# Mixture of experts unrolled, scan steps set later, inverse denominators spread by TensorE

## The diff under test

*Scan.* Only the slots in two tables change.

```diff
-            steps = [(3, parts_of_x(0)), (5, parts_of_x(1)), (8, tanh_of_z(0)), (9, tanh_of_z(1)), (14, copy_rows),
-                     (19, magnitude(1)), (20, magnitude(0)), (21, decayed_magnitude), (23, log)]
+            steps = [(7, parts_of_x(0)), (9, parts_of_x(1)), (13, tanh_of_z(0)), (14, tanh_of_z(1)), (19, copy_rows),
+                     (23, magnitude(1)), (24, magnitude(0)), (25, decayed_magnitude), (27, log)]
...
-            steps = [(7, make_x), (11, make_gate), (16, low_rows), (23, round_off), (24, log_error), (25, add_error), (26, make_delta)]
+            steps = [(8, make_x), (12, make_gate), (17, low_rows), (24, round_off), (25, log_error), (26, add_error), (27, make_delta)]
```

```diff
+            def combine(t):
+                r, u = t // G, t % G
+                out = flat_ps[:, t // SB % 2, t % SB * P:(t % SB + 1) * P]
...
+                pe.matmul(out, eb[:, u, :], gate_t[:, r % 2, :], start=True, stop=False, skip_group_check=True)
+                pe.wait_ge(quartered, t + 1)
+                for n in range(NE // 4):
+                    mm = pe.matmul(out, quarter[:, t % 2, n, :], k["ident"][:, :], start=False, stop=(n == NE // 4 - 1),
+                                   skip_group_check=True)
+                mm.then_inc(flat, 1)
...
+            for t in range(NT + LAG):
+                r, u = t // G, t % G
+                if u == 1 and r + 1 < GROUPS:
+                    route(r + 1)
+                if t + 2 < NT:
+                    experts(t + 2)
+                if u == 6 and r + 1 < GROUPS:
+                    turn(r + 1)
+                if t >= LAG:
+                    combine(t - LAG)
...
+                pool.tensor_tensor(half[:, t % 2, :, :], scaled[:, t % 2, 0:NE // 2, :], scaled[:, t % 2, NE // 2:NE, :], ALU.add)\
+                    .then_inc(halved, 1)
...
+                dve.tensor_tensor(scaled[:, t % 2, :, :], expert_ps[:, t % 2, :, :].rearrange("p n (e c) -> p (n e) c", e=NE // 2),
+                                  gate[:, r % 2, u, :].unsqueeze(2).to_broadcast([P, NE, P]), ALU.mult).then_inc(weighed, 1)
...
+                dve.tensor_tensor(quarter[:, t % 2, :, :], half[:, t % 2, 0:NE // 4, :], half[:, t % 2, NE // 4:NE // 2, :], ALU.add)\
+                   .then_inc(quartered, 1)
...
+            for t in range(NT + 4):
+                if t < NT:
+                    weigh(t)
+                if 1 <= t <= NT:
+                    quarters(t - 1)
+                if t % G == 3 and t // G + 1 < GROUPS:
+                    choose(t // G + 1)
+                if t >= 4 and (t - 4) % SB == SB - 1:
+                    add((t - 4) // SB)
```

```diff
+            load(0, 0)
             sp.wait_ge(inverted, 1)
             sp.dma_start(wide(inv_dram.ap()), small[:, :, :]).then_inc(inv_stored, 16)
+            load(0, 1)
             sp.wait_ge(inv_stored, 16)
-            for b in range(BATCH):
-                sp.dma_start(inv[:, b, :], bass.AP(tensor=inv_dram, offset=b * NH3 * T, ap=[[T, NH3], [0, D3], [1, T]]))\
-                  .then_inc(inv_loaded[b], 16)
+            sp.dma_start(inv[:, :, :], inv_dram.ap().rearrange("b h t -> h b t")).then_inc(inv_loaded, 16)
+            load(1, 0)
+            load(1, 1)
...
+            pe.wait_ge(inv_loaded, 16)
+            for n in range(NCH + 2):
+                if n < NCH:
+                    need(pe, divided, n - 1)
+                    pe.matmul(inv_ps[:, n % 2, :], heads[:, :], inv[:, n // NSB, at(n)], start=True, stop=True).then_inc(spread, 1)
...
+                    pe.matmul(mix_ps[:, g % 2, :], w_out[:, :], ctx[:, g % 2, :], start=True, stop=True).then_inc(mixed, 1)
...
+                    dve.tensor_tensor(ctx[:, n % 2, :], even[:, n // NSB, at(n)], inv_ps[:, n % 2, :], ALU.mult).then_inc(divided, 1)
```

More of the change, by code:

```diff
@@ L661, in _, with load @@
             sp.dma_start(den_odd[:, :, :], wide(den_dram[1])).then_inc(den_loaded, 16)
-            for b in range(BATCH):
-                sp.dma_start(ctx_out[:, b, :], ctx_dram[0, b]).then_inc(loaded[b], 16)
-                sp.dma_start(ctx_odd[:, b, :], ctx_dram[1, b]).then_inc(loaded[b], 16)
+            def load(b, half):
+                part = slice(half * T // 2, (half + 1) * T // 2)
+                sp.dma_start(even[:, b, part], ctx_dram[0, b][:, part]).then_inc(loaded[b][half], 16)
+                sp.dma_start(odd[:, b, part], ctx_dram[1, b][:, part]).then_inc(loaded[b][half], 16)
@@ L681, in _ @@
         @block.gpsimd
         def _(pool):
[L683 to L688, removed]
+            for g in range(NCH):
+                b, half = g // NSB, g % NSB // (NSB // 2)
+                pool.wait_ge(loaded[b][half], 32)
+                pool.tensor_tensor(even[:, b, at(g)], even[:, b, at(g)], odd[:, b, at(g)], ALU.add).then_inc(summed, 1)
@@ L695, in _ @@
             dve.reciprocal(small[:, :, :], den[:, :, :]).then_inc(inverted, 1)
[L696 to L703, removed]
-                dve.tensor_tensor(x, x, mix_ps[:, g % 2, :], ALU.add).then_inc(added, 1)
+            for n in range(NCH + 2):
+                if n < NCH:
+                    dve.wait_ge(summed, n + 1)
+                    dve.wait_ge(spread, n + 1)
+                    need(dve, mixed, n - 1)
+                    dve.tensor_tensor(ctx[:, n % 2, :], even[:, n // NSB, at(n)], inv_ps[:, n % 2, :], ALU.mult).then_inc(divided, 1)
+                g = n - 2
+                if g >= 0:
+                    dve.wait_ge(mixed, g + 1)
+                    x = X[:, g * CH:(g + 1) * CH]
+                    dve.tensor_tensor(x, x, mix_ps[:, g % 2, :], ALU.add).then_inc(added, 1)
 L2_MAX, L2_EXP, L2_W, L2_LAG = 2, 2, 4, 3
@@ new lines, in add @@
+            def add(n):
+                dve.wait_ge(flat, (n + 1) * SB)
+                x = X[:, n * CH:(n + 1) * CH]
+                dve.tensor_tensor(x, x, flat_ps[:, n % 2, :], ALU.add).then_inc(added, 1)
+            choose(0)
+            for t in range(NT + 4):
[7 more added lines that the diff above has]
+                    add((t - 4) // SB)
```

222 lines of the change are left out of this document (103 added, 119 removed).

## The computation

```python
# layer 1, selective scan: 256 inner channels, 16 states, tokens one after another
delta = softplus(einsum('blr,dr->bld', dt, dt_proj_w) + dt_proj_b)
dA = exp(delta[..., None] * A)
dBu = delta[..., None] * B_ssm[:, :, None, :] * xc[..., None]
h = dA_t * h + dBu_t                     # for each token t
y = einsum('bdn,bn->bd', h, C_t)
# layer 2, mixture of 8 experts, the best 2 by router probability
router_probs = softmax(x @ router_w + router_b, axis=-1)
top_p, top_i = top_k(router_probs, 2)
top_p = top_p / sum(top_p, axis=-1, keepdims=True)
expert_out = einsum('bnd,edc->bnec', x, expert_w) + expert_b
out = einsum('bnk,bnkc->bnc', top_p, take_along_axis(expert_out, top_i[..., None], axis=2))
# layer 3, after the attention of 8 heads of 16 channels
out = einsum('bhqk,bkhd->bqhd', softmax(att), v).reshape(Bt, Tt, Ct)
return out @ w_proj
```

## Where the time went without the edit

| | |
|---|---|
| median of 2 plain runs | 7092.94 us (7085.54 and 7100.34) |
| profiled execution | 7072.52 us, span 7070.7 us |
| mean granted TensorE clock | 0.918 of full |
| busy, share of the span | TensorE 85%, VectorE 73%, ScalarE 51%, GpSimd 25% |
| scan, from the first to the last scan | 929.5 to 2343 us |
| experts, routing to the last add | 3222 to 3511 us |
| heads | 5344 to 5423 us |

### Profiler output for the unedited kernel

The page is one execution under the profiler, slowest core; times in us unless marked ns, Lnnn a source line. Parts: engine busy times, 40 slices in busy tenths (PEclk is TensorE's granted clock), DMA queues, the critical chain, the costliest instruction groups (busy, mean ns, idle before and its releaser), DMA issues. The chain is left out here.

```text
span 7070.7 us, 95113 instructions
## 1 busy us (share of the span) xinstructions
PE 6013.1 (85%) x30519; PEld 3509.4 (50%) x30519; DVE 5171.5 (73%) x9587; ACT 3581.7 (51%) x6312; POOL 1765.6 (25%) x1498
## 2 busy tenths in 40 slices
PE   6989667776777799997769999999993899999998
PEld 4767322222222376663333333333331488888886
DVE  5757667776777665656668888888873378888887
ACT  4868544443444444342026666666662455555554
POOL 1222244443444244451000000000001223333331
PEclk9999888887888899998879999999996999999999
DMA  1000011111111000000020000000005322222221
GB/s 45 2 9 2 14 52 51 48 48 48 48 53 49 14 1 1 1 4 0 2 113 25 24 26 25 21 20 15 25 7 155 71 55 55 55 55 55 55 55 44
DMA packets 152861, 255.53 MB, mean 36 GB/s; under 512 B 41564, under 2 KB 121412, under 8 KB 141156
## 3 DMA queue, kind: packets, MB, share of 16 engines
q1 hardware_dynamic: 152404, 249.91, 13.2%
HBM read 208.62 MB, written 40.70 MB: 35 GB/s over the span
## 5 line engine op out<-in xcount | busy, mean ns | idle before, releaser
L624 DVE TENSOR_REDUCE l3s_part_max<-l3s_max_ps 128x1 f32<-128x512 f32 (+3 forms) x2304 | 1349.9, 641 | 253.8 <-PE l3s_max_ps L546 183.0
L603 ACT ACTIVATE l3s_weights<-l3s_exp_ps 128x1024 f32<-128x1024 f32 (+3 forms) x1152 | 1036.1, 952 | 659.5 <-PE l3s_exp_ps L525 402.6
L1641 ACT ACTIVATE lf_w<-lf_w_ps 128x512 fp32r<-128x512 f32 x1024 | 653.7, 644 | 623.8 <-PE lf_w_ps L1582 600.6
L1674 DVE TENSOR_TENSOR lf_w<-lf_w_ps,lf_w 128x512 fp32r<-128x512 f32 x1024 | 700.3, 685 | 235.2 <-ACT lf_w L1641 234.9
L2436 DVE TENSOR_TENSOR_SCAN ss_h<-ss_decay_ps,ss_state,ss_drive 128x512 f32<-128x512 f32 x512 | 640.0, 1274 | 274.5 <-ACT ss_decay_ps L2331 251.8
L546 PE MATMUL l3s_max_ps<-l3s_k,l3s_q 48*128 48x512 f32 (+3 forms) x2304 | 743.6, 473 | 91.3 <-DVE l3s_part_max L624 35.8
L2375 POOL TENSOR_TENSOR ss_drive<-ss_dx,ss_b_row 128x1024 f32<-128x1024 f32 x256 | 636.2, 2488 | 667.4 <-DVE ss_h L2436 666.7
L1582 PE MATMUL lf_w_ps<-lf_toep,lf_u 128*128 128x512 f32 x3072 | 756.4, 395 | 10.5 <-POOL lf_toep L1564 8.9
L1600 PE MATMUL lf_y_ps<-lf_w,stu_nk 128*128 128x512 f32 x3072 | 741.9, 390 | 0.0
L546 PEld LDWEIGHTS l3s_max_ps<-l3s_k,l3s_q 48*128 48x128 f32 x2304 | 321.9, 189 | 750.2 <-DVE l3s_part_max L624 634.6
L1582 PEld LDWEIGHTS lf_w_ps<-lf_toep,lf_u 128*128 128x128 f32 x3072 | 577.7, 188 | 145.7 <-issue 9.7
(11 more groups left out here) (354 smaller groups left out, 9999.2 us busy)
## 6 DMA issues: line engine op xcount, KB each, us to landing
ss_b_row<-ss_rows_dram SPq DMA_DIRECT2D x68, 1024.0 KB, 4.6
stu_toep_raw<-stu_spectra SPq DMA_DIRECT2D x256, 260.0 KB, 5.0
l_qk<-l3p_part SPq DMA_DIRECT2D x8, 2048.0 KB, 10.7
l3s_q<-l_qk SPq DMA_DIRECT2D x64, 128.0 KB
l3s_k<-l_qk SPq DMA_DIRECT2D x64, 128.0 KB
l_ctx<-l3s_out SPq DMA_DIRECT2D x256, 32.0 KB
stu_u_freq<-sf_u_hat SPq DMA_DIRECT2D x64, 128.0 KB, 2.4
lf_u_raw<-stu_u_freq SPq DMA_DIRECT2D x64, 128.0 KB, 5.5
```

Of the source, the lines that this page charges most:

```text
L603: act.activation(weights[:, e % PW_RING, :, q0:CH], exp_ps[:, e % E_RING, :, q0:CH], ACT.Exp, scale=scale)\
L624: dve.tensor_reduce(part_max[:, u, t, ck:ck + 1], max_ps[:, g % M_RING, 0:width], AX, ALU.max).then_inc(reduced, 1)
L1641: act.activation(w[0][:, G % WB, :, b, :, par], w_of(n), ACT.Copy).then_inc(high, 1)
L1674: dve.tensor_tensor(w[1][:, G % WB, :, b, :, par], w_of(n), w[0][:, G % WB, :, b, :, par].bitcast(F32), ALU.subtract)\
```

## A guess before measuring

Stages follow behind barriers: late decays hold the scan, no engine fills the experts, late inverses hold the heads. Savings 64 + 84 + 25 = 173 us from 7072.52 give 6899.5, with 20.4 for plain runs 6920; range 6800 to 7015.

## Measured

The kernel now needs 1.5% less time.

| | kernel before | changed kernel |
|---|---|---|
| median of the runs | 7092.94 us (2 runs) | 6984.02 us (6982.89 and 6985.15) |
| ratio, 95% interval | | 0.9849 (0.982 to 0.9878) |
| profiled execution's span | 7070.7 us | 6981.1 us |

What follows compares the result with a forecast made beforehand.

Steps and rivals of the forecast that it cites:

- C: Scan: VectorE's weighing of state 2 newly waits for C, spread behind x(1) on TensorE; 4.8 us a pair of chunks.
- make_x: Scan: moved to slot 8, it meets a GpSimd drive and waits 1.25 us, twice a pair of chunks, 2.5.
- drive 15: Scan: GpSimd's last drive comes late behind the later make_delta; VectorE waits 1.4 us in a pair's even chunk.
- The rival without new waits: Scan: old waits go and hardly any replace them, 190 us saved there, 299 in all, 6794; chance 0.14.
- the one without gain: Scan: VectorE's waits on its own later partners take all the gain; 109 us saved in all, 6984; chance 0.17.
- the 90% that was to show it: Experts, sign of being right: stage near 205 us with TensorE above 90% busy at the upper level.
- the bound of 3.5 us a tile: Experts: upper bound of TensorE's time per tile, expected 2.9; at 3.5 the stage saves 53 us.
- TensorE has two tiles' experts and sums in hand, and stands some 1.3 us: Experts: while VectorE works out the next round's gates, TensorE idles only 1.3 us a round; stage 205 us for 289.
- The third rival's port: Experts: GpSimd takes the port ahead of each quarter sum, VectorE 3.33 us a tile, 61 us saved; whole rival's chance 0.11.
- 32 products of 0.91, 29 us: Heads: TensorE's spreads and mixes once the inverses land, within a stage saving of 25 us.
- 4 cold: Heads: some 4 us added to the spreads and mixes for TensorE starting at the lower clock.
- The rival with the clock: TensorE stays at 1.2 GHz in scan and experts, +100 and +78 us, heads nothing, 7271; chance 0.04.

Runs made afterwards that it cites:

- e6: Changed kernel with four quarter-sum buffers in place of two, gates in one piece; ratio to the kernel before 0.9804, experts' stage 211.3 us.
- e1: Changed kernel with the heads' inverses and mask in 128 rows (8 filled, 120 zero inverses); ratio to the kernel before 0.9808, heads 54.6 us.
- e5: Changed kernel with 24 idle TensorE products ahead of its wait for the inverses, spreads still over 8 rows; one run, 6977.28 us.
- e8: Changed kernel with only the four taps of x(1) spread over two states, one a slot; ratio to the kernel before 0.9836, scan 1320.8 us.
- e4: Changed kernel with one x tap per slot in place of two and later z products; ratio to the kernel before 0.997, scan 1418.3 us.
- e2: Changed kernel with 12 idle TensorE products ahead of its wait for the inverses; ratio to the kernel before 0.9873, heads 86.8 us.
- e7: Changed kernel with the next round's gates in three pieces, behind tiles 2, 4 and 6; ratio to the kernel before 0.9828, experts' stage 219.2 us.

## Afterwards

### Why the prediction was right and wrong

**The total: in the range, with some luck.** Predicted were 173 us, and 89.6 went between the two profiles: the scan came out nearly as said, the experts 38 us short, the heads 31, and the attention took 8.6 more. Of these 83 us the forecast misses only 64, because it had added 20.4 us for plain runs that are slower than the profiled one; those of the changed kernel are not (6984.02 and 6982.89).

**Scan: right, by its steps.** The added costs over the whole scan, predicted (eight pairs) and read from the groups above (waits and lengthened durations, after less before): C 38 and 47.1 (31.2 to 47.5 in the seven profiles); make_x 20 and 18.2; make_gate 13 and 14.6 (1.5 us of waits before); low_rows 24 and 20.7 (4.2 before); round_off 20 and 18.3; drive 15 11 and 15.9. Sum 126 and 135, against 190 and 194 that went. Besides, add_error and make_delta change places beside GpSimd's drive (20.4 to 36.0 us and 36.1 to 20.3), which cancels. The waits for GpSimd's port came as longer instructions. The rival without new waits and the one without gain both fall, although the kernel's time is exactly that of the second (6984): a total that fits shows no mechanism.

**Experts: the sum held, one term did not.** A tile at the upper level takes 2.78 us (experts at 3227.74, the next at 3230.52) and an eighth of a routing of 1.85, 3.0 in all, predicted 2.9; TensorE is busy for 217 of 242 us, just under the 90% that was to show it. (In the sum, the bound of 3.5 us a tile gives 243 us and so 46 less, not 53. That this is what was measured is chance: the tiles took 3.0.) Wrong was "TensorE has two tiles' experts and sums in hand, and stands some 1.3 us". It had one tile in hand: with two buffers VectorE's quarter sum of tile t waits for the flat sum of tile t-2, and that stands in TensorE's queue behind the experts of tile t+2. That wait stands in the code the prediction walked through, and was left out of its walk. VectorE therefore reaches the gates late, TensorE stands 3.6 us, and its first products after that run wholly or partly at the lower level. With the buffers (e6) the stage is 211.3, against 205 predicted. The third rival's port is at work too, but not as a limit: in the changed kernel 17 of the 64 quarter sums start while a half sum of GpSimd runs and take 0.96 to 1.47 us, the others 0.41 to 0.43 (predicted 0.31). None of the 17 stands right ahead of the gates of a next round, and TensorE has no gaps over 0.4 us but its seven stands. In e6 no quarter sum is longer than 0.43.

**Heads: the start right, the rate wrong.** The first spread came 21.6 us after the first load; predicted 20. Wrong was "32 products of 0.91, 29 us": their stretch took 63, since the clock stayed at 0.50. With 128 rows (e1) the spreads, the mixes and the last add take 32.0 us, where the sum had 34.5. Of that the "4 cold" (a start at the lower level) came from no row; e1 shows 2.3 (its first six passes take 5.42 us, 3.10 at the upper level in e5). The rival with the clock was written for the scan and the experts and said "heads nothing"; it came in the one stage where it was ruled out, for a cause that was not thought of. The price of 8 rows is the 30 us between the changed kernel and e1.

### What to carry to other kernels

A double buffer's wait is part of the path: before granting an engine a lead of so many tiles, follow which product frees the buffer it writes next, and where that product stands in the other queue. When steps are made later, name what is hidden behind the old wait (here C) and move that too, by as little as will do: beside the changed kernel's profile the scan of e8 was 34 us shorter and that of e4 64 longer. Before a stage of one profile is compared with that of another, look at how far profiles of the same code lie apart, here 22 us in the scan. A matmul that contracts over few rows can cost more than its columns; read the granted clock of the stretch it is put into.

### What the runs showed that was not expected

- A stretch of TensorE that is busy without a gap can stay at 1.2 GHz: 62.86 of 63 us, clock 0.50, with every second product over 8 rows; at 128 rows it is 0.91 (e1), and the upper level, once there, is lost again (e5). The Trainium skill, "TensorE: Matmul & The Clock Gate", section "What's actually happening", says the clock follows how busy the engine has been; here busy by the profile was not enough. Numbers of rows between 8 and 128 were not tried in this place; the last layer's attention, whose products contract over 48, 50 and 128 rows, runs at a clock of 0.95. The scan, at 0.86, has four passes over 8 rows per chunk as well (dt, 983 ns each before and 642 after); whether padding those would help it was not tried.
- The same scan code took 1332.4 us in e1 and 1354.8 in e2 and e7. The waits for C were 31.2 and 47.5 us, at a granted clock of 0.89 and 0.87 (e1 and e2). Runs of one kernel differ in the same way: the four of e6 took 6937.0 to 6963.4 us, the shortest at a clock of 0.937 and the longest at 0.928. What sets the clock in one run and the other stays open.
